# Moving the differences and the third bank ahead of the weighted sum, and the unpaired scores behind it

**Profiler page.** The page is one execution under the profiler, slowest core; times in us unless marked ns, Lnnn a source line. Parts: engine busy times, 40 slices in busy tenths (PEclk is TensorE's granted clock), DMA queues, the critical chain, the costliest instruction groups (busy, mean ns, idle before and its releaser), DMA issues. The chain is left out here.

```text
span 397.8 us, 12167 instructions; the slowest of 8 cores (396.6 to 397.8 us)
## 1 busy us (share of the span) xinstructions
PE 383.8 (96%) x4558; PEld 201.0 (51%) x4558; DVE 375.4 (94%) x933; ACT 367.7 (92%) x626; POOL 322.9 (81%) x279
## 2 busy tenths in 40 slices
PE   7989989999999999999999999999999999999996
PEld 4665835554445454555454545555454444544333
DVE  8897999799999999999999999999999999999774
ACT  6968897699999999999999999999999999999882
POOL 5020465599999999999999999999999999998671
PEclk9999999899999999999999999999999999999999
DMA  7999437301110101010101020201020202020100
GB/s 183 261 353 325 127 87 162 92 20 31 23 33 19 32 23 34 18 40 12 38 15 42 10 47 8 48 5 47 5 45 7 50 3 50 2 54 4 37 6 5
DMA packets 25479, 23.92 MB, mean 60 GB/s; under 512 B 18735, under 2 KB 21977, under 8 KB 24910
## 3 DMA queue, kind: packets, MB, share of 16 engines
q1 hardware_dynamic: 25422, 23.16, 22.0%
HBM read 19.55 MB, written 3.51 MB: 58 GB/s over the span
## 5 line engine op out<-in xcount | busy, mean ns | idle before, releaser
L628 POOL TENSOR_TENSOR ring<-ring,adj_sb 124x698 f32<-124x698 f32 (+1 forms) x176 | 289.4, 1650 | 20.0 <-ACT ring L832 7.0
L827 ACT ACTIVATE ring<-t_ps 124x842 f32<-124x842 f32 x161 | 139.9, 869 | 0.2
L1432 PE MATMUL o_ps<-ring,v_sb 124*9 124x339 f32 (+4 forms) x1408 | 133.5, 450 | 1.4 <-DVE ring L1112 0.2
L1227 PE MATMUL s_ps<-k_ops,q_ops 63*64 63x422 f16 (+3 forms) x684 | 126.2, 438 | 1.3 <-DVE part_max L1086 1.2
L1077 DVE TENSOR_REDUCE part_max<-s_ps 128x1 f32<-128x510 f32 (+1 forms) x171 | 114.2, 668 | 2.0 <-PE s_ps L1227 1.8
L1378 PE MATMUL t_ps<-q_ops,k_ops 64*64 64x512 f16 (+1 forms) x804 | 103.4, 419 | 0.6 <-DMA q_ops<-neg_max 0.2
L1086 DVE CUSTOM_DVE_ANT_0 diff<-s_ps,diff 128x422 f32<-128x422 f32 (+1 forms) x171 | 101.4, 593 | 0.7 <-ACT diff L768 0.7
L768 ACT ACTIVATE diff<-s_ps 128x422 f32<-128x422 f32 (+1 forms) x171 | 90.2, 527 | 7.1 <-PE s_ps L1227 4.1
L1227 PEld LDWEIGHTS s_ps<-pair_ops,q_ops 63*64 63x64 f16 x342 | 31.6, 182 | 93.4 <-issue 83.9
L1227 PE MATMUL s_ps<-pair_ops,q_ops 63*64 63x422 f16 (+1 forms) x342 | 76.8, 446 | 0.2 <-ACT diff L768 0.2
L1227 PEld LDWEIGHTS s_ps<-k_ops,q_ops 63*64 63x64 f16 x684 | 61.0, 184 | 6.4 <-DVE part_max L1086 2.7
(11 more groups left out here) (221 smaller groups left out, 345.3 us busy)
## 6 DMA issues: line engine op xcount, KB each, us to landing
adj_sb<-in_adj_t SPq DMA_DIRECT2D x2, 2708.0 KB, 23.2
k_ops<-k_split SPq DMA_DIRECT2D x68, 42.3 KB, 1.9
q_ops<-q_split SPq DMA_DIRECT2D x32, 84.6 KB, 2.4
adj_sb<-in_adj_t SPq DMA_DIRECT2D x1, 2031.0 KB, 33.2
ring<-in_wqk SPq DMA_DIRECT2D x1, 1024.0 KB, 19.4
ring<-in_adj_mine SPq DMA_DIRECT2D x1, 1001.0 KB, 10.9
v_sb<-v_rows SPq DMA_DIRECT2D x17, 47.6 KB
o_cols<-o_sb SPq DMA_DIRECT2D x45, 11.9 KB
```

What stands on the lines that cost most here:

```text
L628: tt(probs[t][A, cols], probs[t][A, cols], adj[A, t, cols], ALU.mult).then_inc(pool_probs, 1)
L827: nc.scalar.activation(probs[i][A, 0:EDGES[2]], pair_ps[A, 0:EDGES[2]], ACT.Exp, scale=SCALE).then_inc(exp_done, 1)
L1227: ins = mm(out[side:side + SCORE_ROWS, :], keys[:, side:side + SCORE_ROWS], moving, start=True, stop=True)
L1432: ins = mm(o_ps[32 * c:32 * c + VROW, at:at + w], v_sb[b][0:ROWS, t * VROW:(t + 1) * VROW], probs[t][0:ROWS, c0:c0 + w], start=t == 0, sto ...
```

**Timings so far.**

| what | before |
| --- | --- |
| time, median of 3 runs | 399.31 us (399.24 to 411.64) |
| the profiled execution | 399.61 us |
| its span, slowest core | 397.8 us (cores 396.6 to 397.8) |
| busy PE, DVE, ACT, POOL | 383.8, 375.4, 367.7, 322.9 us |

**Reference program.**

```python
q = (x @ Wq.T).reshape(d, n, h)          # d = 128 "heads", n = 1354, h = 8
k = (x @ Wk.T).reshape(d, n, h)
v = (x @ Wv.T).reshape(d, n, h)
a = jnp.einsum('dnh,dmh->dnm', q, k) * scale
a = a + spatial_encoding + edge_encoding  # both are adj
a = jax.nn.softmax(a, axis=2)
out = jnp.einsum('dnm,dmh->dnh', a, v)
return out.reshape(n, h * d) @ Wo.T
```

**Modification.** On TensorE the differences of the tile ahead and the third bank of the present tile come right behind the addition to the second bank, ahead of the weighted sum; the unpaired scores and the even scores of the tile before come behind the weighted sum, ahead of the next two banks. So that neighbours can stand in different halves of the rows, the even scores move from the upper to the lower half, and the third bank from the lower to the upper. The other engines' programs are the same.

```diff
@@ even_scores @@
-                g = GROUPS[1]
+                g = GROUPS[0]
                 score(even_ps, max_queries(h, s, g), k_ops[h % 3][g:g + MAX_ROWS, 0:2 * pairs_of(m):2]).then_inc(evens_ready, 1)
@@ shifted_third @@
-                    g = (GROUPS[1] - side, side, GROUPS[0])[c]
+                    g = (GROUPS[1] - side, side, GROUPS[1])[c]
@@ the loop over heads and tiles @@
                     if ahead:
                         add_adjacency(h, i)
-                    if pairs and not ahead:
-                        even_scores(*pairs)
+                        diff_scores(*ahead)
+                        shifted_third(h, i, 2)
                     finish_sums((h - 1) * TILES + i - QUIET)
                     for tile in sums_beside(h, i):
                         weighted_sum(*tile)
                     if h == 1 and 1 <= i <= len(EXTRA_SUMS):
                         extra_sum(i - 1)
                     if ahead:
-                        diff_scores(*ahead)
                         single_scores(*ahead)
-                        shifted_third(h, i, 2)
-                    if pairs and ahead:
+                    if pairs:
                         even_scores(*pairs)
                     if following and after_tile(*following):
                         shifted_third(*following, 0)
```

**Forecast.** VectorE's 1.71 us per tile was taken as the bound, the changed loop as level with it at 1.68 to 1.73; a cost of nothing to 3 us, against a few tenths returned, gave 400.8 us, range 397.5 to 407.5.

**Effect.** Run time went up by 1.7%.

The changed kernel takes 405.93 us (median of 4 runs, 405.74 to 405.99); the kernel before, run beside it, 399.27 us. The ratio is 1.0168, 95% interval 1.0155 to 1.0180: 6.7 us slower.

The account below looks back on a forecast made before the run.

Parts of the forecast that it names:

- at most 3 had been worked out: Main loop: the new order costs between nothing and 0.02 us per tile, times 161 tiles, 3 us.
- VectorE leads, so earlier differences return nothing: Main loop: VectorE's pair maximum starts every 1.71 us without waiting; an earlier start of the differences returns at most 2.7 us.
- Small waits: VectorE, main loop: its slack goes, so small waits should show before the single maximum; no size given.
- The change touches one loop, over the next even scores, the banks and the addition: TensorE and VectorE: this loop, with both maxima and weighted sum, grows from 3.08 to 3.35 to 3.46 us for two tiles.
- ScalarE's earlier start as a gain of some tenths: Main loop: ScalarE's earlier start returns a few tenths, set against the small waits before the single maximum.
- The estimate ended level with VectorE's lap: Main loop: the lengthened loop takes 1.68 to 1.73 us per tile, level with VectorE's 1.71.
- The way to the other side, 409 us, if TensorE can't overlap unpaired and even scores: Even scores wait for pair maximum: 0.05 to 0.07 us per tile, 8 to 11 us more; slower by over 2% 0.16.

**Why the prediction was right in its range and wrong in the loop.**

The forecast was 400.8 us, 397.5 to 407.5, most likely within 2% of before. Measured were 405.93 us against 399.27, 1.7% slower: inside the range, but 6.7 us where at most 3 had been worked out.

**The main cause.** In the new order the differences come so early that ScalarE's relu must wait for the pair maximum to free its buffer, and the next differences must wait for the relu; behind them stand the weighted sum and the unpaired scores, whose maxima come next. Unpaired scores, single maximum, pair maximum, relu, differences, weighted sum and unpaired scores again form a loop of 3.50 us for two tiles, 1.75 per tile, above the 1.71 us that VectorE needs. The number that shows a loop through both maxima: with the single maximum cut to half its columns and VectorE filled up to the same load, the changed order took 398.08 us and the old one 397.74. With the loop 0.27 us shorter, the loss of 6.7 us is gone. That it goes over ScalarE is read from the trace: between 100 and 360 us the relu starts 0.69 us after the pair maximum in nearly every tile, and the differences 0.05 us after the relu's end in 126 of 143, where before the change it was at least 0.55 us. No run took this link away by itself.

**VectorE leads, so earlier differences return nothing: right.** It had been said that at most 2.7 us of waits were to be won. In the changed kernel ScalarE gets the differences so early that it waits 8.1 us for VectorE to free their buffer. Small waits were also forecast ahead of the single maximum; and they are there: in 100 of 143 tiles between 100 and 360 us it started within 0.04 us of the signal that its scores were ready.

**The change touches one loop, over the next even scores, the banks and the addition: this step failed.** A loop over two tiles with both maxima and the weighted sum in it was right. So was the size of the loop that was named, 3.35 to 3.46 us: with the single maximum halved and nothing filled in, TensorE took 0.52 us from the even scores to the next differences, from there it takes 0.42 to the weighted sum and 0.68 to the unpaired scores, and with 0.53 + 0.60 + 0.65 over VectorE that is an estimated 3.40 us, 1.70 per tile. That is not above VectorE's 1.71. But the prediction counted ScalarE's earlier start as a gain of some tenths, and left out that the relu's buffer is freed by the pair maximum. The runs showed that wait as a link in place of the even scores: 0.69 us from pair maximum to relu and 0.58 from relu to differences, 1.27 together, where the way over the even scores has 0.65 + 0.52 = 1.17. The 0.10 us more make 3.50 us out of 3.40. A smaller term was short as well: the unpaired scores were taken with their shown length of 0.48 us, where the maximum starts 0.53 us after them.

The estimate ended level with VectorE's lap, so nearly every hundredth beyond it is paid 161 times: the mean distance of two single maxima between 100 and 360 us rose from 1.776 to about 1.816 us, and 0.04 x 161 is 6.4 us. That the time still lies in the stated range is luck, as far as the loop goes: the loss came by a way that the sum left out.

On the 0.42 us, the Trainium skill's page "TensorEngine Tiling (Array Packing)", under Key Properties, says that a change of tiling mode drains TensorE. The trace fits that: from banks of 512 columns on quarters of the array to the weighted sum on all its rows took 0.42 us, from the addition's 144 columns 0.23. How much of it is the drain no run here separates.

On the 0.05 us between 0.48 and 0.53, the page "Perfetto Trace Analysis" of the Trainium skill, under Tensor Engine Instruction, says that a matmul's end in a profile is estimated and that the semaphore becomes visible later. The trace agrees: end at 157.76 (157.28 + 0.48), the waiting maximum starts at 157.81.

**The way to the other side, 409 us, if TensorE can't overlap unpaired and even scores: not what happened.** Between 100 and 360 us the even scores do wait for the pair maximum in most tiles (97 of 143), but they start only 0.01 us after the unpaired scores in the median, and up to 0.38 in the tile with the copy of the sums, whose lap hardly grew (2.14 us against 2.13). As the differences wait for ScalarE afterwards, the price of 0.05 to 0.07 us a tile isn't this wait's.

**Level with the bound isn't free.** With the weighted sum back in its place and only the new pairs kept, the kernel took 402.34 us, though most of its laps are VectorE's 1.71: it lost 3.1 us, most of it in single laps of 1.77 to 1.79 ahead of the tiles with extra VectorE work, and they too went with the shorter maximum (397.79 us). Why just those laps slip is not shown.

**What to carry to other kernels.**

When several engines are nearly full and share single buffers, write down the loops that close over the buffers, through all engines and over as many tiles as they take, and compare each with the busiest engine's lap; an order that leaves an engine's work unchanged can still put a long stage into such a loop. An engine that gets its input earlier may wait for its output buffer instead, and pass that wait on: look for the loop that this closes. Take the links as distances from start to start, not as instruction lengths, and do not book a loop that ends level with the bound as free: here a loop about 2% above it cost 6.7 us. Short waits hide in the overlap of consecutive instructions, so look at the distances between the starts of one recurring instruction: here an alternating pair was a loop over two tiles, and its sum the loop's length.

**What the runs showed of the hardware that had not been expected.**

VectorE's idle columns showed 0.6 us of a loss of 6.7 us: between 100 and 350 us VectorE counts as busy for 247.89 us of 250 in the changed kernel and 248.34 in the one before. The weighted sum started 0.42 us after a pair of 422- and 512-column score banks, but 0.23 us after the short addition; that difference stayed without effect as long as the loop was shorter than VectorE's lap (398.08 us with it, 397.74 without).
